# Attention setup of batch 0: all masks by TensorE, maxima by tensor_reduce, v projections and a weight split moved

**Profiler page.** One profiled execution on the slowest core, in us unless ns is written; L12 is line 12 of the kernel. 1 busy time (PEld: TensorE's weight loads), 2 busy tenths in 40 slices (PEclk: granted clock), 3 DMA queues, 4 the chain that ended last, 5 costly groups with the idle time before them and its releaser, 6 DMA issues.

```text
span 318.1 us, 6494 instructions
## 1 busy us (share of the span) xinstructions
PE 294.5 (93%) x2184; PEld 236.2 (74%) x2184; DVE 239.3 (75%) x728; ACT 146.8 (46%) x297; POOL 168.2 (53%) x250
## 2 busy tenths in 40 slices
PE   6989899899999999998899999999999999999970
PEld 3867566676767667676788888888888888877860
DVE  3599877999899888769575495674947769657685
ACT  3633275555646555676443533445244452351420
POOL 4970064954635554662641744727448273586624
PEclk9999999999999999999999999999999999999996
DMA  6766585031422200002341060320504105052111
GB/s 191 235 207 230 184 329 175 3 112 56 107 63 59 83 23 7 5 2 82 121 144 57 2 200 0 123 79 2 201 0 151 51 10 193 0 164 71 33 33 33
DMA packets 27541, 30.38 MB, mean 95 GB/s; under 512 B 3026, under 2 KB 18998, under 8 KB 27510
## 3 DMA queue, kind: packets, MB, share of 16 engines
q1 hardware_dynamic: 27012, 29.75, 29.5%
q10 hardware_dynamic: 498, 0.23, 0.3%
HBM read 22.27 MB, written 7.50 MB: 94 GB/s over the span
## 4 chain that ended last, share of the span: by engine, by line
PE 61%; DVE 17%; issue 9%; POOL 5%; ACT 4%; DMA 1%; POOLq 0%; ACTq 0%; DVEq 0%
PE banks L1358 21%; PE banks L1405 12%; PE banks L1288 5%; PE banks L1297 4%; POOL silu_w L631 4%; PE banks L1317 3%; DVE banks L885 3%; ACT probs L690 3%; PE banks L1286 2%; PE banks L1341 2%; PE banks L1301 2%; PE banks L1243 1%; PE banks L1257 1%; PE banks L1321 1%; DVE causal_keys L865 1%
## 5 line engine op out<-in xcount | busy, mean ns | idle before, releaser
L1358 PE MATMUL banks<-f_hi,up_gate 128*128 128x512 f32 x256 | 97.3, 418 | 2.0 <-DVE hid_w L1083 1.1
L631 POOL TENSOR_TENSOR silu_w<-silu,wb_sb 128x512 f32<-128x512 f32 x48 | 62.5, 1318 | 20.7 <-ACT silu L785 15.7
L785 ACT ACTIVATE silu<-banks,gate_b 128x512 f32<-128x512 f32 x64 | 43.6, 684 | 44.5 <-PE banks L1358 32.6
L1083 DVE SCALAR_TENSOR_TENSOR hid_w<-banks,b_cols,silu_w 128x512 f32<-128x512 f32 x48 | 35.8, 746 | 36.8 <-POOL silu_w L631 34.7
L690 ACT ACTIVATE probs<-banks 128x1024 f32<-128x1024 f32 x64 | 48.4, 808 | 29.3 <-PE banks L1297 29.3
L1358 PEld LDWEIGHTS banks<-f_hi,up_gate 128*128 128x128 f32 x256 | 48.3, 189 | 13.3 <-DVE hid_w L1083 3.8
L885 DVE CUSTOM_DVE_ANT_0 banks<-banks,causal_keys 128x256 f32<-128x256 f32 x128 | 51.0, 451 | 4.0 <-PE banks L1288 3.9
L1405 PEld LDWEIGHTS banks<-down_w,hid_w 128*128 128x128 f32 x384 | 50.1, 191 | 3.9
L1405 PE MATMUL banks<-down_w,hid_w 128*128 128x128 f32 x384 | 50.5, 275 | 0.0
L1358 PE MATMUL banks<-f_lo,up_gate 128*128 128x512 f32 x128 | 50.2, 392 | 0.0
L560 POOL TENSOR_TENSOR step<-step 1x1 f32<-1x1 f32 x64 | 11.8, 185 | 62.1 <-ACT probs L690 62.0
(11 more groups left out here) (181 smaller groups left out, 505.7 us busy)
## 6 DMA issues: line engine op xcount, KB each, us to landing
wb_sb<-w_rows SPq DMA_DIRECT2D x48, 256.0 KB, 4.2
q_st<-qk_rows SPq DMA_DIRECT2D x8, 384.0 KB
k_st<-qk_rows SPq DMA_DIRECT2D x32, 96.0 KB
x_sb<-in_L_attn_x_dram SPq DMA_DIRECT2D x4, 256.0 KB, 3.9
qk_rows<-qk_parts SPq DMA_DIRECT2D x2, 512.0 KB, 3.1
qk_rows<-qk_parts SPq DMA_DIRECT2D x1, 1024.0 KB, 4.7
qk_rows<-xb_sb SPq DMA_DIRECT2D x1, 1024.0 KB, 4.7
qk_rows<-x SPq DMA_DIRECT2D x1, 1024.0 KB, 6.4
```

Source lines behind the costliest of these rows:

```text
L631: pool.tensor_tensor(silu_w[e % 2][:], silu[e % 2][:], wb_sb[s % 2][:, e, :], ALU.mult).then_inc(silu_w_done, 1)
L785: act.activation(silu[u % 2][:], gate_bank[u % 2], ACT.Silu, bias=gate_b[:, e:e + 1]).then_inc(silu_done, 1)
L1083: dve.scalar_tensor_tensor(out=dst[:], in0=up_bank[u % 2], scalar=up_b, in1=factor[:], op0=ALU.add, op1=ALU.mult).then_inc(hid_done, 1)
L1358: last = pe.matmul(bank, w, f[s % NF][:], start=(k == 0), stop=(k == 2))
```

**Starting point.**

| what | value |
|---|---|
| median of 3 runs | 320.34 us (320.22 to 321.1) |
| the profiled execution's own time | 320.29 us |
| its span | 318.1 us |
| busy: PE, VectorE (DVE), ScalarE (ACT), GpSimd (POOL) | 294.5 (93%), 239.3 (75%), 146.8 (46%), 168.2 (53%) us |
| mean granted TensorE clock | 0.992 |
| chain that ended last, by engine | PE 61%, DVE 17%, issue 9%, POOL 5%, ACT 4% |
| DVE L885, the masking maxima, 128 ops of 256 keys | 51.0 us busy, 451 ns each |
| DVE L879, the tensor_reduces, 32 | 22.0 us busy, 689 ns each |

**Computes.**

```python
def _L0_attn_ref(x, Wq, bq, Wk, Wv, Wo, bo):
    q = (x @ Wq + bq).reshape(b, s, H, HD).transpose(0, 2, 1, 3)
    k = (x @ Wk).reshape(b, s, H, HD).transpose(0, 2, 1, 3)
    v = (x @ Wv).reshape(b, s, H, HD).transpose(0, 2, 1, 3)
    scores = einsum('bhqd,bhkd->bhqk', q, k) / sqrt(HD)
    scores = scores - slopes[None, :, None, None] * positions[None, None, None, :]
    scores = where(causal, scores, -1e9)
    out = einsum('bhqk,bhkd->bhqd', softmax(scores), v)
    return out.transpose(0, 2, 1, 3).reshape(b, s, H * HD) @ Wo + bo

def _L0_ffn_ref(x, ...):
    for j in range(2):
        # top 2 of 6 experts; h = up(x); h = silu(gate(h)) * h; down(h)
        ...
        y = residual + combined + share_out
        xf = y * rsqrt(mean(y * y) + 1e-6) * norm_w[j]
    return xf

x = layernorm(x + attention(x))
x = layernorm(x + ffn(x))
```

**Patch.** For batch 0 alone, the pieces of queries 128 to 255 get their mask from a TensorE matmul too, over the last 128 keys of each head, and their maxima from one tensor_reduce of 2 x 256. causal_keys is then first used for batch 1, and its two ops move behind batch 0's maxima. The v projections of groups 2 and 3 leave the loop over the twelve pieces and come behind the transposes of the maxima; ten warm matmuls there become four. ScalarE copies the maxima and sends half of their rows ahead of the two copies of v. The waits that stood in one place on v and on the low parts of q and k are put before the instructions that need them. The low parts of up leave the setup and are made ahead of the last batch.

```diff
--- before.py
+++ after.py
@@ -48,7 +48,7 @@
 ROWS_EXP = ROWS_MAX + 2 * HU
 FW_FIRST, FW_REST = 8, 13
 QSCALE = float(HD) ** -0.5
-WARM_FIRST, WARM_SPLITS, WARM_STACK, WARM_ROWS, WARM_LAST = 7, 3, 6, 10, 3
+WARM_FIRST, WARM_SPLITS, WARM_STACK, WARM_ROWS, WARM_LAST = 7, 3, 6, 4, 3
 LN_EPS = 1e-5
 C, E, TOPK = 2, 6, 2
 NS = 2
@@ -368,10 +368,10 @@
 
         steps = [(g, rnd) for rnd in range(C) for g in range(NG)]
 
-        def m_rows_in(eng, b):
+        def m_rows_in(eng, b, us=range(U)):
 
             eng.wait_ge(mT_copied, b + 1)
-            for u in range(U):
+            for u in us:
                 eng.dma_start(q_st[b % NST][ROWS_MAX:ROWS_EXP, u, :].bitcast(F32),
                               m_rows[2 * HU * u:2 * HU * (u + 1), :].bitcast(F32)).then_inc(m_in[b % NST][u], 16)
 
@@ -551,6 +551,7 @@
             def stage_v(b, p):
 
                 wait_from_1(pool, av_done, 4 * (b - 1))
+                pool.wait_ge(v_copied, b // 2 + 1)
                 pool.tensor_copy(v_st[p][:, :, :, 0:HD], v_sb[:, bass.ds(b * TB, TB), :].rearrange("p t (h d) -> p t h d", h=H)).then_inc(v_ready, 1)
 
             def causal_select(n, r, half):
@@ -596,7 +597,6 @@
             pool.wait_ge(v_copied, 1)
             stage_v(0, 0)
             pool.wait_ge(o_loaded, 32)
-            pool.wait_ge(v_copied, NG)
             batch(0, 0, True, False)
             for b in range(1, B - 1):
                 batch(b, b % 2, False, False)
@@ -767,10 +767,11 @@
 
             qk_high(2, 6)
             qk_high(3, 8)
+            copy_m(0)
+            m_rows_in(act, 0, range(2))
             copy_v(2, 10)
+            m_rows_in(act, 0, range(2, U))
             copy_v(3, 11)
-            copy_m(0)
-            m_rows_in(act, 0)
             for b in range(B):
                 batch(b, b % 2, b == 0, b == B - 1)
 
@@ -862,8 +863,6 @@
             dve.tensor_copy(ident_bf[:], ident[:]).then_inc(cast_done, 1)
             dve.wait_ge(causal_loaded, 16)
             dve.tensor_copy(causal_bf[:], causal[:].rearrange("p (o d) -> p o d", o=1).broadcast_to((P, 4, P))).then_inc(cast_done, 1)
-            dve.tensor_scalar(causal_keys[:, 0:P], causal[:], 0.0, None, ALU.mult).then_inc(cast_done, 1)
-            dve.tensor_copy(causal_keys[:, P:S], causal[:]).then_inc(cast_done, 1)
 
             def maxima(b, k):
                 u, part = divmod(k, 3)
@@ -875,7 +874,7 @@
                 else:
                     h0 = HU * u + 2 * (part - 1)
                     dst, heads = m_neg[:, 1, h0:h0 + 2], 2
-                if part == 0:
+                if part == 0 or b == 0:
                     dve.tensor_reduce(dst, bank_of_max(b, k).rearrange("p (h k) -> p h k", h=heads), AX.X, ALU.max, negate=True).then_inc(max_done, 1)
                 else:
 
@@ -1029,7 +1028,6 @@
 
             dve.wait_ge(fw_first, 16 * FW_FIRST)
             dve.wait_ge(fw_hi, 1)
-            dve.tensor_tensor(up_lo[:], up_w[:], up_hi[:].bitcast(F32), ALU.subtract).then_inc(fw_lo, 1)
             for half in range(2):
                 dve.wait_ge(fw_hi, 2 + half)
                 dve.tensor_tensor(gate_lo[:, 4 * half:4 * half + 4, :].rearrange("p n i -> p (n i)"), banks[:, 5 + half, :],
@@ -1041,6 +1039,8 @@
             for k in range(NBANK):
                 maxima(0, k)
             split_m(0)
+            dve.tensor_scalar(causal_keys[:, 0:P], causal[:], 0.0, None, ALU.mult).then_inc(cast_done, 1)
+            dve.tensor_copy(causal_keys[:, P:S], causal[:]).then_inc(cast_done, 1)
             qk_low(2)
             qk_low(3)
 
@@ -1059,6 +1059,7 @@
                                      op0=ALU.mult, op1=ALU.add).then_inc(rw_split, 1)
             for b in range(B // 2, B - 1):
                 batch(b, 2, False)
+            dve.tensor_tensor(up_lo[:], up_w[:], up_hi[:].bitcast(F32), ALU.subtract).then_inc(fw_lo, 1)
             batch(B - 1, 2, True)
 
             def hid_w_free(s, e):
@@ -1275,6 +1276,8 @@
 
                 ring = 2 if b == 0 or b == 1 and k < 2 else NMAX
                 wait(pe, max_done, NBANK * b + k + 1 - ring)
+                if b == 1 and k == 2:
+                    pe.wait_ge(qkl_done, 2 * NG)
                 if b == 1 and k == 0 or b > 1 and k == 2:
                     pe.wait_ge(mT_copied, b)
                 bank = bank_of_max(b, k)
@@ -1282,11 +1285,12 @@
                     first, heads, width, q0 = HU * u, HU, P, 0
                 else:
                     first, heads, width, q0 = HU * u + 2 * (part - 1), 2, S, P
-                if part == 0:
-                    pe.matmul(bank.rearrange("p (h k) -> p h k", h=heads), ident_bf[:], causal_bf[:, 0:heads, :],
+                masked = part == 0 or b == 0
+                if masked:
+                    pe.matmul(bank.rearrange("p (h k) -> p h k", h=heads)[:, :, width - P:width], ident_bf[:], causal_bf[:, 0:heads, :],
                               start=True, stop=False, skip_group_check=True)
                 pe.matmul(bank.rearrange("p (h k) -> p h k", h=heads), q_st[p][0:ROWS_MAX, u, q0:q0 + P], k_st[p][0:ROWS_MAX, first:first + heads, 0:width],
-                          start=part > 0, stop=True, skip_group_check=True).then_inc(s_done, 1)
+                          start=not masked, stop=True, skip_group_check=True).then_inc(s_done, 1)
 
             def scores_for_exp(b, u):
                 n = 4 * b + u
@@ -1296,6 +1300,8 @@
                 for j in range(HU):
                     last = pe.matmul(exp_bank0[:, S * j:S * j + S], k_st[p][0:ROWS_EXP, HU * u + j, 0:P], q_st[p][0:ROWS_EXP, u, :])
                 last.then_inc(st_done, 1)
+                if n == 0:
+                    pe.wait_ge(v_copied, 3)
                 wait(pe, exp_done, 2 * n)
                 for j in range(HU):
                     last = pe.matmul(exp_bank1[:, P * j:P * j + P], k_st[p][0:ROWS_EXP, HU * u + j, P:S], q_st[p][0:ROWS_EXP, u, P:S])
@@ -1332,6 +1338,8 @@
 
             def transpose_o(b, p, t):
                 if t == 0:
+                    if b == 0:
+                        pe.wait_ge(v_copied, NG)
                     pe.wait_ge(ot_copied, 4 * (b + 1))
 
                     wait_from_1(pe, res1_done, b)
@@ -1481,19 +1489,16 @@
                 scores_for_max(0, k)
                 if k in (1, 3, 5, 7):
                     if k == 5:
-                        pe.wait_ge(fw_lo, 3)
+                        pe.wait_ge(fw_lo, 2)
                     project_x(2 + k // 5, k // 2 % 2)
-                if k >= NBANK - 4:
-                    if k == NBANK - 4:
-                        pe.wait_ge(gb_ready, 2)
-                    i = k - (NBANK - 4)
-                    project_v(2 + i // 2, range(2 * (i % 2), 2 * (i % 2) + 2))
+                if k == NBANK - 1:
+                    pe.wait_ge(gb_ready, 2)
             transpose_m(0)
+            for g in range(2, NG):
+                project_v(g, range(GT))
             keep_warm(WARM_ROWS, ident_bf[:], 1)
 
 
-            pe.wait_ge(qkl_done, 2 * NG)
-            pe.wait_ge(v_copied, NG)
             pe.wait_ge(o_loaded, 32)
             for b in range(B):
                 batch(b, b % 2, b == 0, b == B - 1)
@@ -1512,6 +1517,7 @@
             pe.wait_ge(exp_done, 8 * B)
             gate(0, 0)
             transpose_o(B - 1, 1, 0)
+            pe.wait_ge(fw_lo, 3)
             up(0, 0)
             transpose_o(B - 1, 1, 1)
             gate(0, 1)
```

**Predicted.** The prediction took VectorE's chain to bound the setup; an earlier first maximum and shorter maxima, mostly given back by TensorE work behind the transposes, left 0.4 us: 320.3 - 0.4 = 319.9 us, range 318.9 to 320.9.

**Outcome.** New time over old: 1.0053, so slower.

| | before | changed |
|---|---|---|
| median | 321.14 us (320.22 to 322.1, 12 runs) | 323.01 us (321.46 to 324.64, 12 runs) |
| ratio to before, 95% interval | | 1.0053 (1.0035 to 1.007) |
| profiled execution, own time and span | 320.29, 318.1 us | 322.52, 320.7 us |
| mean granted TensorE clock of the profiled execution | 0.992 | 0.978 |

A forecast was written before the change was run, and what follows sets the result against it.

The forecast's parts named there:

- the first maximum would come 0.5 us earlier: Setup on VectorE: with both causal_keys ops and up's low parts moved, batch 0's first maximum starts about 22.2 us, not 22.75.
- from the first maximum to the transposes: Batch 0's maxima on VectorE: twelve tensor_reduces of 0.67 us plus split and bubbles take 9.4 us, not 10.5.
- two v projections and four warm matmuls: TensorE behind batch 0's transposes: 3.44 us of work replaces ten warm matmuls of 2.16 us, giving back most of the gain.
- the sum: Whole kernel: 320.3 us before, less 0.4 us from the setup, nothing charged for up's moved low parts, gives 319.9 us.
- in the sparser loop: Batch 0's loop of maxima, with v projections moved out: TensorE might lose another 0.5 us, counted only towards a slower result.
- the case for slower: Last batch: up's low parts delay GpSimd's batch 6 selects by 1.21 us, TensorE loses 0.5: 321.4 us; chance of slower 0.14.
- a gain of 0.4 us: End of setup: batch 1's first scores move from 35.84 to about 35.4 us, and later batches shift as a whole.
- the moved low parts of the up weights: Ahead of the last batch: their 1.21 us fit VectorE's 1.41 us idle gap awaiting GpSimd's rstd; cost nothing or a tenth.

**Why the prediction was wrong.**

The main cause: moving the v projections out of the loop left TensorE with little to do at the loop's end and with nothing for 1.3 us before the transposes of the maxima. After that its granted clock fell from 1.00 to 0.50, from 2.4 to 1.2 GHz, for almost 7 us, and the path to batch 0's first exponentials ran through just this stretch. With five warm matmuls put into the standstill, and nothing else, the changed kernel takes 320.46 us where it took 323.01 without them. Its ratio to the kernel before, timed beside it, goes from 1.0053 to 0.9977. With the v projections back in the loop, ten warm matmuls behind the transposes again and all else as changed it takes 320.76 us. With the v projections moved and batch 0's maxima left as before it takes 325.48, so the faster maxima are not what brings the drop.

The time from the release of the first scores to batch 0's first exponentials carries the comparison. From there to the first silu of the mixture it is equal but for two kernels, and behind that silu it is 169.3 to 169.4 us in all five:

| kernel | first scores | first exponentials | between | against before | on to the first silu | median against before |
|---|---|---|---|---|---|---|
| before | 21.56 us | 38.37 us | 16.81 us | | 110.30 us | |
| changed | 22.15 | 41.10 | 18.95 | +2.14 | 110.29 | +1.87 |
| changed, five warm matmuls in the standstill | 22.52 | 38.58 | 16.06 | -0.75 | 110.74 | -0.84 |
| changed, v projections back in the loop | 22.23 | 38.11 | 15.88 | -0.93 | 111.48 | -0.54 |
| v projections moved, maxima as before | 22.05 | 42.97 | 20.92 | +4.11 | 110.31 | +4.18 |

The last column is the difference of the medians of runs timed together, the others are of one profiled execution each. The two need not agree closely: the profiled execution of the kernel before took 320.29 us, among the quickest of its runs.

The prediction said that the first maximum would come 0.5 us earlier, bound by the scores. Counted from the release of the first scores that was right: it comes 0.67 us behind it, before 1.19. From the span's start it came at 22.82 us and before at 22.75, since the release was 0.59 us later in this execution.

It said that from the first maximum to the transposes it would take 9.4 us and not 10.5. That was right too: 9.2 us (22.82 to 32.03).

It said that two v projections and four warm matmuls would put 3.44 us behind the transposes in place of 2.16. At the full clock this is what they take: 2.63 + 0.88 = 3.51 us with the standstill filled. As changed, the stretch from the transposes to the first exponentials took 9.07 us, and 6.26 with the clock kept up: 2.8 us that stood nowhere in the sum. This is the step that failed. The sum took every TensorE duration from rows at the full clock and never asked whether the clock would stay there, though the change thinned out the end of the loop and took six of ten warm matmuls away. A loss of 0.5 us "in the sparser loop" was named only in the case for slower, and it was too small by a factor of more than five.

With the clock kept up, the rest of the sum holds in kind. It forecast a gain of 0.4 us; the kernel with the standstill filled gained 0.84 us in the medians and 0.75 us up to the first exponentials. The sum also started from 320.3 us, the median of three runs; over twelve runs the kernel before has 321.14. So 0.8 of the 3.1 us between the predicted 319.9 and the measured 323.01 is the starting point, and the other 2.3 is the forecast gain of 0.4 and the measured loss of 1.87.

The granted clock has two levels in these traces, 1.00 and 0.50. In the changed kernel it fell after TensorE had been busy for 0.08 us in a stretch of 1.4 us, and not where those 1.4 us were filled. The v matmuls start 0.11 us apart at the one level and 0.21 at the other. The Trainium skill, "TensorE: Matmul & The Clock Gate", Part 1, says that the array's clock is gated to half when the engine has been idle and released when it has been busy, 1.2 and 2.4 GHz. The traces agree on the two levels and on a fall that follows a time with little work, though TensorE was at work again, on dense matmuls, when it came.

The prediction said that the moved low parts of the up weights would cost nothing, and its case for slower was that they would hold back GpSimd. The first came true and the second in part. The low parts took 1.88 us and not 1.21, next to a GpSimd select of the usual 0.62 us, and GpSimd's rstd took 1.65 us and not 0.69. The op of VectorE that waits for rstd then starts 95.83 us behind batch 0's first exponentials and not 94.90, but the first silu comes 110.29 us behind them against 110.30 before, so the delay was taken up on the way. The Trainium skill, "SBUF — State Buffer", Terms, states that VectorE and GpSimd share a port pair that one instruction holds to its end while the other is blocked. Those two stretched rows agree with it.

What stays open: whether the standstill alone or the thin pieces ahead of it brought the drop. Filling the standstill was enough to prevent it, but no run filled the pieces and left the whole standstill; with the v projections back in the loop TensorE still stood for 0.61 us ahead of the transposes, and 0.79 us in the kernel before, with the clock up. Two of the twelve runs of the changed kernel kept a mean clock of 0.993 (321.46 and 322.11 us), so the drop does not come in every run; why is not known. These two are still slower than all ten runs with the standstill filled (320.06 to 321.07 us), and no trace of them shows where.

**What to carry to other kernels.**

Before work is moved out of a stretch in which TensorE waits for another engine, ask what will keep TensorE busy there; the work may have been what held its clock up. Count a lost clock by the matmuls on the path behind it, not by the idle time: 1.3 us of standstill cost 2.8 us from the transposes to the first exponentials here, and five warm matmuls of 1.1 us in all gave them back. Here they did it in front of the wait, where the engine would stand; the four that stood behind the v projections came when the clock had already fallen.

**What the runs showed of the hardware that was not expected.**

In the changed kernel the clock did not fall in the standstill: TensorE had been working again for 1.7 us, on dense matmuls, when the granted clock went from 1.00 to 0.50. With the maxima as before it fell within the standstill, at a time when TensorE had done 0.26 us of work in 1.4 us. In both it stayed down for almost 7 us or longer although TensorE was busy again: in the changed kernel TensorE was busy for 6.36 of the 6.6 us from 33.7 to 40.3 us, at a granted clock of 0.52 and 0.50.

An earlier setup met a new wait. With the clock kept up, batch 1 waited for the DMA that brings the rows of the maxima, 0.18 us with the standstill filled and 0.90 with the v projections back in the loop. In the latter case the way from batch 0's first exponentials to the first silu took 1.18 us longer than before, so that execution kept nothing of the setup's 0.93 us, while the medians keep 0.54. What delayed these rows was not tried.
